# Layer norm, attention and a ternary gated MLP in one launch: store, attention and load order changed across five stages

**Profiler page.** One profiled execution on the slowest core, in us unless ns is written; L12 is line 12 of the kernel. 1 busy time (PEld: TensorE's weight loads), 2 busy tenths in 40 slices (PEclk: granted clock), 3 DMA queues, 4 the chain that ended last, 5 costly groups with the idle time before them and its releaser, 6 DMA issues.

```text
span 2853.6 us, 39681 instructions; the slowest of 8 cores (2803.7 to 2853.6 us)
## 1 busy us (share of the span) xinstructions
PE 2640.3 (93%) x12774; PEld 1217.2 (43%) x12774; DVE 1552.3 (54%) x1810; ACT 1274.4 (45%) x2019; POOL 214.6 (8%) x345
## 2 busy tenths in 40 slices
PE   4999999999899999999888888989899899968998
PEld 2444444444344444444333444434344344423443
DVE  6322445322477777877777777765333643436432
ACT  4323565533366676676655666544345211101111
POOL 0000000000000000000111111110000000000000
PEclk9789999999999999999999999999999999989999
DMA  9478989897478778876787777763762255584553
GB/s 291 154 223 255 288 267 288 281 286 234 127 200 227 228 230 229 233 222 179 219 223 241 227 235 235 225 219 107 243 224 96 97 158 175 162 263 137 163 160 108
DMA packets 174730, 596.32 MB, mean 209 GB/s; under 512 B 21184, under 2 KB 29632, under 8 KB 160192
## 3 DMA queue, kind: packets, MB, share of 16 engines
q1 hardware_dynamic: 142976, 488.89, 57.9%
q0 software_dynamic: 31552, 104.88, 10.1%
HBM read 488.83 MB, written 104.86 MB: 208 GB/s over the span
## 4 chain that ended last, share of the span: by engine, by line
PE 73%; DMA 10%; DVE 8%; issue 5%; ACT 2%; DVEq 1%; SPq 0%; POOL 0%; ACTq 0%; POOLq 0%
PE pu L600 24%; PE pf L689 23%; PE pya L762 10%; PE po L721 8%; PE pyc L762 5%; DMA s_q<-w3b 4%; PE pyb L762 2%; DMA w3f<-w 2%; DVE ring L1059 2%; DMA sres<-s_s 1%; DVE w3b L1183 1%; DVE hs L1141 1%; DVE ta L1135 1%; ACT w3b L920 1%; DVE tb L1135 1%
## 5 line engine op out<-in xcount | busy, mean ns | idle before, releaser
L689 PE MATMUL pf<-xn,ring 128*128 128x512 f16 x2816 | 647.1, 386 | 75.2 <-DVE ring L1059 40.6
L600 PE MATMUL pu<-xn,wq 128*128 128x512 f16 x3072 | 695.7, 391 | 7.7 <-ACT xn L820 5.4
L600 PEld LDWEIGHTS pu<-xn,wq 128*128 128x128 bf16 x3072 | 307.1, 100 | 390.1 <-issue 94.6
L689 PE MATMUL pf<-t,ring 128*128 128x512 f16 x2112 | 473.0, 382 | 0.0
L689 PEld LDWEIGHTS pf<-xn,ring 128*128 128x128 bf16 x2816 | 272.9, 99 | 415.4 <-issue 122.3
L762 PE MATMUL pya<-X,lb 128*128 128x512 f16 x1408 | 319.6, 385 | 42.0 <-DMA lb<-s_q 20.2
L1026 DVE CAST ev<-pu 128x512 bf16<-128x512 f32 x96 | 121.9, 1270 | 427.5 <-PE pu L600 427.5
L689 PEld LDWEIGHTS pf<-t,ring 128*128 128x128 bf16 x2112 | 206.0, 99 | 240.1 <-issue 7.2
L809 ACT CAST ev<-pu 128x512 bf16<-128x512 f32 x96 | 115.2, 1200 | 363.3 <-PE pu L600 363.3
L801 ACT ACTIVATE sgn<-wst,thr 128x1024 bf16<-128x1024 f32 x176 | 202.8, 1153 | 78.5 <-DVE ring L1059 64.8
L721 PE MATMUL po<-aoc,wo 128*128 128x512 bf16 x1024 | 223.5, 382 | 10.2 <-DMA aoc<-s_ao 8.8
(11 more groups left out here) (97 smaller groups left out, 2370.2 us busy)
## 6 DMA issues: line engine op xcount, KB each, us to landing
gx<-w SPq DMA_DIRECT2D x88, 1024.0 KB, 9.9
wst<-w SPq DMA_DIRECT2D x176, 512.0 KB, 6.0
w3f<-w SPq DMA_DIRECT2D x256, 352.0 KB, 4.8
lb<-s_q SPq DMA_DIRECT2D x64, 704.0 KB, 5.6
s_hid<-hs POOLq DMA_DIRECT2D x88, 256.0 KB, 4.7
s_q<-w3b POOLq DMA_DIRECT2D x128, 176.0 KB, 4.7
X<-s_hid SPq DMA_DIRECT2D x8, 2816.0 KB, 27.8
gx<-xt SPq DMA_DIRECT2D x16, 1024.0 KB, 11.5
```

The source lines that it names most:

```text
L600: mm = pe.matmul(out=pu[u % 6][:], lhsT=wq[b % RQ][:, i * 128:(i + 1) * 128], rhs=xn[:, i, tb * 512:(tb + 1) * 512], start=(i == 0), stop= ...
L689: mm = pe.matmul(out=banks(q, i, p)[:], lhsT=a_buf(q, USES[i])[:, b * 128:(b + 1) * 128], rhs=moving(i, p, b), start=(b == 0 and i in (A11 ...
```

**Starting point.**

- median of three runs: 2828.5 us (2827.79, 2828.5, 3156.12)
- the profiled execution's own time: 2855.09 us
- its span (slowest core): 2853.6 us
- spans of the cores: 2803.7 to 2853.6 us
- PE busy: 2640.3 us, 93%
- DVE busy: 1552.3 us, 54%
- ACT busy: 1274.4 us, 45%
- POOL busy: 214.6 us, 8%
- mean granted TensorE clock, slowest core: 0.966
- HBM: 208 GB/s over the span

**Computes.**

```python
def _quantize(w):
    gamma = jnp.mean(jnp.abs(w))
    return jnp.clip(jnp.round(w / (gamma + EPS)), -1.0, 1.0)

xn = _layernorm(x, axis=-1)                      # x: 16384 tokens x 2048
# attention: for each token, among its own 16 heads of 128
q, k, v = ((xn @ W.T).reshape(B, S, 16, 128) for W in (Wq, Wk, Wv))
scores = einsum('bshd,bsgd->bshg', q, k) / sqrt(128)
s = einsum('bshg,bsgd->bshd', softmax(scores), v).reshape(B, S, 2048) @ Wo.T
# MLP: w1, w2 are 5632 x 2048, w3 is 2048 x 5632
hidden = sigmoid(xn @ _quantize(w1).T) * (xn @ _quantize(w2).T)
g = silu(hidden @ _quantize(w3).T)
x = x + s * g
```

**Modification.** The diff does several things at once.

- First stage: the first five weight tiles instead of four run over each token block as it arrives; the loads of tokens and weights, the casts and the statistics are interleaved anew.
- Attention: a batch every fourth step from step 8 (before, every three or four from step 4); scores, mask and exponent come one step later each.
- w3: three buffers w3b instead of two, stored by SyncE instead of GpSimd, at the step of the piece. VectorE quantizes two of four left operands of the next row pair earlier in its step.
- Projection: the first three and the last three tiles of Wo run token block by token block.
- Way back: the right operands' sums start inside the projection; the order of rows turns back in the second half, so that row 7 keeps its left operands; a copy on ScalarE moves ahead of an activation; loads of residuals move ahead of those of left operands.

```diff
 def attention_steps():
-    for pair in range(NQD // 2):
-        steps += [14 * pair + e for e in ((1, 4, 8, 11) if pair < 11 else (1, 6, 11))]
-    return steps[1:NBAT + 4]
+    return [8 + 4 * k for k in range(NBAT + 3)]
 def qkv_units():
-    first = [(b, tb) for tb in range(NB) for b in range(4)]
-    return first + [(b, tb) for b in range(4, NQKV) for tb in range(NB)]
+    first = [(b, tb) for tb in range(NB) for b in range(5)]
+    return first + [(b, tb) for b in range(5, NQKV) for tb in range(NB)]
 def o_units():
-    first = [(j, tb) for j in range(3) for tb in (0, 1)] + [(j, tb) for j in range(3) for tb in (2, 3)]
-    return first + [(j, tb) for j in range(3, KD) for tb in range(NB)]
+    return ([(j, tb) for tb in range(NB) for j in range(3)] + [(j, tb) for j in range(3, KD - 3) for tb in range(NB)]
+            + [(j, tb) for tb in range(NB) for j in range(KD - 3, KD)])
...
+def back_row(u):
+    return u if u < 8 else 15 - u
 def back_slots():
...
+        if u == UN // 2:
+            slots.append(o)
+            continue
...
-    w3b = [at(f"w3b{i}", 199 * K + 8 * W3C + i * 2 * W3C, [128, W3C], BF16) for i in range(2)]
+    w3b = [at(f"w3b{i}", (199 * K + 8 * W3C, 199 * K + 10 * W3C, 126 * K)[i], [128, W3C], BF16) for i in range(3)]
...
# SyncE, first loads
-        for t in range(1, 4):
-            load_x(t)
+        load_x(1)
         load_tile(0)
+        load_x(2)
+        load_x(3)
+        load_tile(1)
         load_x(4)
-        load_tile(1)
         load_x(5)
+        load_tile(2)
...
# SyncE, step n (the same store is taken out of GpSimd's program, where it stood at step n with r = n - 1 - W3Q0)
+            r = n - W3Q0
+            if 0 <= r < NP3:
+                sp.wait_ge(sQ3, r + 1)
+                sp.dma_start(out=d_q3[r // W3N, :, (r % W3N) * W3C:(r % W3N + 1) * W3C], in_=w3b[r % 3][:]).then_inc(sQ3S[r % 3], 16)
...
# SyncE, ahead of the way back
-                load_left(0, "A12")
...
         load_left(0, "A11")
-        sp.wait_ge(sOU, len(UO))
         load_left(0, "A21")
         load_left(0, "A22")
+        sp.wait_ge(sOU, len(UO))
+        load_left(0, "A12")
...
# SyncE, way back: residual loads first, then
-                    load_left(u + 1, ("A21", "A22", "A11", "A12")[i])
+                if u == 7 and i < 4:
+                    sp.wait_ge(sY, 7 * u + i + 1)
+                    load_operand(1, (C12, C22, C11, C21)[i], (0, 1, 4, 5)[i])
+                elif u + 1 < UN and i < 4:
+                    sp.wait_ge(sY, 7 * u + i + 1)
+                    if i < 3:
+                        sp.wait_ge(sSB, 4 * left_set(u) + (3 if i == 0 else 4))
+                    load_left(u + 1, ("A21", "A22", "A11", "A12")[i])
...
# TensorE
-            if n - 1 in ev_at and ev_at[n - 1] < NBAT:
-                scores(ev_at[n - 1])
+            if n - 2 in ev_at and ev_at[n - 2] < NBAT:
+                scores(ev_at[n - 2])
...
# ScalarE
-                if r >= 2:
-                    act.wait_ge(sQ3S[r % 2], 16 * (r // 2))
-                act.sign(out=w3b[r % 2][:], in_=w3f[r % 2][:], bias=thr[2][:]).then_inc(sQ3G, 1)
+                if r >= 3:
+                    act.wait_ge(sQ3S[r % 3], 16 * (r // 3))
+                act.sign(out=w3b[r % 3][:], in_=w3f[r % 2][:], bias=thr[2][:]).then_inc(sQ3G, 1)
...
-            if n - 3 in ev_at and ev_at[n - 3] < NBAT:
-                exp_batch(ev_at[n - 3])
+            if n - 4 in ev_at and ev_at[n - 4] < NBAT:
+                exp_batch(ev_at[n - 4])
...
                 elif i == S2_T2:
-                    act.wait_ge(sYA, 3 * u + 1)
-                    act.activation(out=ya[:], in_=ya[:], func=Act.Silu, scale=0.5).then_inc(sG, 1)
                     act.wait_ge(sY, 7 * u + 3)
                     if u > 0:
                         act.wait_ge(sOUT, 4 * (u - 1) + 3)
                     act.copy(out=yb[:], in_=pya[u % 2][:]).then_inc(sYC, 1)
+                    act.wait_ge(sYA, 3 * u + 1)
+                    act.activation(out=ya[:], in_=ya[:], func=Act.Silu, scale=0.5).then_inc(sG, 1)
...
# VectorE
+            elif i >= 5 and q + 1 < NQD:
+                quant(q + 1, i - 3)
...
-            if i in (0, 1, 5, 6) and q + 1 < NQD:
-                quant(q + 1, {0: 0, 1: 1, 5: 2, 6: 3}[i])
+            if i in (0, 1) and q + 1 < NQD:
+                quant(q + 1, i)
...
+            if u in (56, 58):
+                right_sums(0, (u - 56) // 2)
...
-        right_sums(0, 0)
+        right_sums(0, 2)
+        right_sums(0, 3)
         left_sum(0, 0)
-        right_sums(0, 2)
         left_sum(0, 1)
```

More of the change, by code:

```diff
@@ L84, with left_set @@
 USES = {A11_B11: MK_A11, A12_B21: MK_A12, S2_T2: MK_S2, S1_T1: MK_S1, S3_T3: MK_A21, S4_B22: MK_S4, A22_T4: MK_A22}
+def back_row(u):
+    return u if u < 8 else 15 - u
+def left_set(u):
+    return u if u < 8 else u - 1
 def back_slots():
-    slots = [dict(A11=0, A12=5, A21=1, A22=2, S1=3, S2=6, S4=4)]
+    slots = [dict(A11=0, A12=1, A21=5, A22=6, S1=2, S2=3, S4=4)]
     for u in range(1, UN):
         o = slots[-1]
+        if u == UN // 2:
+            slots.append(o)
+            continue
         slots.append(dict(A21=o["A11"], A22=o["A12"], A11=o["S2"], A12=o["S1"], S1=o["A21"], S2=o["S4"], S4=o["A22"]))
@@ L166, in build_program @@
     wo = [at(f"wo{i}", (120, 124, 199)[i] * K, [128, D], BF16) for i in range(3)]
-    ssb = [at(f"ssb{i}", (176, 203, 187)[i] * K, [128, T], BF16) for i in range(3)]
+    ssb = [at(f"ssb{i}", (176, 193, 203)[i] * K, [128, T], BF16) for i in range(3)]
     XB = HK * 512 * 2
@@ L240, in build_program @@
     sQ3G, sQ3 = mksem("q3_sign"), mksem("q3")
-    sQ3S = [mksem(f"q3_st{i}") for i in range(2)]
+    sQ3S = [mksem(f"q3_st{i}") for i in range(3)]
     sAOL = [mksem(f"ao_ld{i}") for i in range(NB)]
@@ L315, in hs_block, with late_tile @@
         return 4 * (q // 2) + c
+    def late_tile(u):
+        t = 4 + 4 * (u // 5) + u % 5
+        return t if u % 5 < 4 and t < NT else None
     def gam_range(n):
-        if n < 4 or n > 43:
+        if n < 5 or n > 43:
             return range(0)
-        return range((n - 4) * 88 // 40, (n - 3) * 88 // 40)
+        return range((n - 5) * 88 // 39, (n - 4) * 88 // 39)
     def ev_aps(u):
@@ L368, in sp_program @@
         sp.dma_start(out=ident[:], in_=d_id).then_inc(sCST, 16)
-        for t in range(1, 4):
-            load_x(t)
+        load_x(1)
         load_tile(0)
+        load_x(2)
+        load_x(3)
+        load_tile(1)
         load_x(4)
-        load_tile(1)
         load_x(5)
+        load_tile(2)
         load_x(6)
-        load_tile(2)
         load_x(7)
         load_tile(3)
-        for t in range(8, 12):
-            load_x(t)
+        load_x(8)
+        load_x(9)
         load_tile(4)
-        for t in range(12, 16):
+        for t in range(10, 16):
             load_x(t)
         sp.dma_start(out=ones[:], in_=d_ones).then_inc(sCST, 16)
-        for n in range(4, NQKV):
-            if n > 4:
-                load_tile(n)
+        for n in range(5, NQKV):
+            load_tile(n)
             for g in gam_range(n):
@@ L419, in load_w3 @@
             sp.dma_start(out=w3f[r % 2][:], in_=d_w3[j, :, p * W3C:(p + 1) * W3C]).then_inc(sW3L[r % 2], 16)
-        load_half(2 * NQKV + 4)
-        load_half(2 * NQKV + 5)
+        for h in range(2 * NQKV + 4, 2 * NQKV + 8):
+            load_half(h)
         for b in range(2):
@@ L474, in sp_program @@
                     sp.wait_ge(sHS[i], 16 * len(range(i, 2 * NQD, NHS)))
-                for i in range(2):
-                    sp.wait_ge(sQ3S[i], 16 * NP3 // 2)
+                for i in range(3):
+                    sp.wait_ge(sQ3S[i], 16 * len(range(i, NP3, 3)))
                 load_operand(0, C12, 2)
-                load_left(0, "A12")
             elif h == W_O + 9:
@@ L551, in pool_program @@
                 store_hid(q, {2: C11, 5: C22, 6: C12}[i])
[L552 to L555, removed]
             for b in range(NA):
@@ L589, in qkv_unit @@
             b, tb = UQ[u]
-            if u < 16:
+            if u < 20:
                 pe.wait_ge(sXN, 8 * (tb + 1))
@@ L605, in pe_program @@
             transpose_tile(t)
-        for u in range(16):
+        for u in range(20):
             qkv_unit(u)
-            if u + 4 < NT:
-                transpose_tile(u + 4)
-        for u in range(16, len(UQ)):
+            if late_tile(u):
+                transpose_tile(late_tile(u))
+        for u in range(20, len(UQ)):
             if u == len(UQ) - 12:
@@ L696, in pe_program @@
                 attention(ev_at[n])
-            if n - 1 in ev_at and ev_at[n - 1] < NBAT:
-                scores(ev_at[n - 1])
+            if n - 2 in ev_at and ev_at[n - 2] < NBAT:
+                scores(ev_at[n - 2])
             if n == W3S0 - 1:
-                assert n not in ev_at and n - 1 not in ev_at
+                assert n - 3 in ev_at
                 k = max(ev_at[m] for m in ev_at if m < n)
@@ L767, in left_loads @@
     def left_loads(u, n):
```

(100 more changed lines are left out.)

42 lines of the change are left out of this document (18 added, 24 removed).

**Predicted.** TensorE, busy 2640 of 2854 us, was taken as the bound, so only its gaps and clock could give time. Terms of 45, 8, 25, 7 and 3 us made 88, 80 kept: 2748 us, range 2715 to 2795.

**Outcome.** Run time went down by 3.7%.

The changed kernel takes 2727.33 us (median, lowest 2724.23) against 2834.08 us for the kernel before (lowest 2827.79). The ratio is 0.9627, 95% interval 0.9588 to 0.9666, which is 106 us less (2726.30 against 2831.98 us, the means of the executions compared). The time lies within the stated range, and the gain is 26 us beyond the 80 us that the prediction kept.

What follows compares the result with a forecast made beforehand.

Steps and rivals of the forecast that it cites:

- the 80 us that the prediction kept: Whole kernel: the predicted gain, 80 us kept of a sum of 88 us.
- 45 us for the second stage: Where w3 is quantized: 45 us gained of TensorE's 65.9 us waiting for quantized blocks (40.6) and ScalarE's copy (25.3).
- it halved the wait for the quantized blocks: Where w3 is quantized: this 40.6 us wait goes only in part, since w3f keeps two buffers and loads take 4.5 us.
- feared that it would make the loads late and cost 20 us: Stores on SyncE: loads behind them land later, ScalarE is held; edges' gain lost and 20 us more, 2850 us.
- 3 us with either sign: Kernel start: fifth tile fills a little of the 24.7 us token wait, first token tiles queue behind weights; 3 us.
- taken as 8 us: Projection: starts with three units on block 0, so the 8.8 us wait for aoc goes, say 8 us.
- 25 us at its start: Way back, start: operands loaded and summed before the projection ends; waits of 20.2 and 9.7 us fall to some 5.
- 7 us at its middle: Way back, middle: row 7 keeps its left operands, so loads and four sums drop out; 7 us.
- The deduction of 8 us for what might return: Whole sum: 88 us cut to 80, since shorter gaps can return as SyncE queue waits or a lower granted clock.

**Why the prediction was right, and where its steps missed.**

The forecast was 2748 us, 80 us less than before; measured were 2727.33 us, 106 us less (ratio 0.9627, 0.9588 to 0.9666). The direction, the stage with the largest gain and its main mechanism were right: where w3 is quantized, ScalarE stood behind the stores of two buffers (w3b), and what came behind it in its order came late. Several terms of the sum were not right, and the total came out near because their errors partly cancelled. "Second stage" below is the one that multiplies by w1 and w2 and quantizes w3 beside it; its times are means over the eight cores.

**The main cause.** The third buffer w3b is the largest single part. With the stores on GpSimd in both kernels, the second stage took 1222.9 us with two buffers and 1188.9 us with three, 34 us less. The rest was found by putting things back into the changed kernel. With two buffers and the stores on GpSimd the second stage took 1222.9 us instead of 1192.5 us, and the kernel 2752.39 us; with the old attention steps put back as well, 1240.7 us and 2769.73 us; before the change the stage took 1258.2 us. So 48 of the 66 us of this stage belong to the buffer and the attention's places together (30 and 8 us if undone alone, 10 us only together).

**The other 17.5 us.** About 8 us of them stand at the start of the stage. Before, SyncE waited 21.9 us for a store of v, and two loads of w1 and w2 stood behind this wait, so that TensorE waited 7.6 to 9.3 us, once, on every core; the change issues these loads first, and the wait is gone. This is read from the traces; no run put the old order back alone. For the other 9 us one edit is left, a move in VectorE's order that quantizes two left operands earlier. What it is worth beside the old buffers is not shown: where w3 is quantized, TensorE waited 75.1 us with it and 71.1 us without it on core 4, with two buffers and the old attention steps in both. With the third buffer in place and the move undone, the stage took 1187.8 us, 5 us less, so there it is worth nothing.

**The step that missed: 45 us for the second stage.** The prediction counted two waits of TensorE, 40.6 us for the quantized blocks and 25.3 us for ScalarE's copy of the attention result, and took 45 us of these 65.9. The stage gave 66 us. The step had three faults. First, it halved the wait for the quantized blocks because the loads of w3f, with two buffers, would hold ScalarE next. They do, and yet the wait shrank to 1.8 us: on core 4 from 1290 to 1840 us, ScalarE's waits ahead of the signs of w3 went from 178.9 us to 134.2 us, and VectorE's wait for these signs, before and then after, from 118.2 to 74.4 us:

```profile
DVE w3b L1183 <- ACT w3b L920: 118.2, 61, 5.7
```

```profile
DVE w3b L1210 <- ACT w3b L942: 74.4, 52, 5.1
```

Second, it put the wait for the quantized blocks down to the stores. With the stores freed by the third buffer and only VectorE's quantizing late again, this wait was 34.6 us on core 4, as large as the 33.0 us of before, and the stage was no longer for it. So the move in VectorE's order, to which the prediction gave no term, took the name of the wait away, and the buffer took the time. Third, two names of waits were taken for the whole cost. Before, TensorE waited 101 us in this stage on the slowest core in all (40.6, 25.3, 20.5, 13.2 and smaller ones), and after 51 us; the 20.5 us, for ScalarE's copy of a product, hold the 9.3 us at the start of the stage and were in no term. Its matmuls for w1 and w2 were also busy 10.3 us less (1120.1 and 1109.8 us).

**The store on SyncE.** The prediction gave it no term of its own and feared that it would make the loads late and cost 20 us. It cost little at most: with three buffers and the stores on GpSimd the second stage took 1188.9 us, 3.6 us less than with the stores on SyncE.

**The start of the kernel, taken as 3 us with either sign.** It gave 9.8 us, and 10.6 us came back with the old first stage (four weight tiles first, the old order of loads and casts). The step looked at the wait for the normalised tokens, which stayed (24.7 us before, 29.2 us after), and not at the gaps of TensorE between 40 and 110 us. With five tiles first, TensorE was busy 77.1 us of the 80 us from 40 us on, with four 67.0 us (core 4), and the granted clock from 40 to 80 us was 1.00 instead of 0.91.

**The projection, taken as 8 us.** It gave 5.7 us. The wait for the attention result shrank from 8.8 to 2.3 us on the slowest core, and 3.8 us of waits for the copies out of the projection's buffers came new.

**The way back, taken as 25 us at its start and 7 us at its middle.** It gave 22.6 us in all, and the largest wait was put in the wrong place. The 20.2 us wait for left operands did not stand at the start but at the middle, where the right operands are loaded anew. TensorE's waits before, slowest core, first 2249 to 2340 us, then 2500 to 2620 us:

```profile
PE pya L762 <- ACT y L1002: 9.7, 1, 9.7
PE pya L762 <- DVE lb L1302: 4.0, 1, 4.0
```

```profile
PE pya L762 <- DMA lb<-s_q: 20.2, 1, 20.2
PE pya L762 <- DVE X L1270: 6.3, 2, 3.7
PE pyb L762 <- DMA lb<-s_q: 3.4, 1, 3.4
```

After, the middle (2400 to 2500 us) waits for the right operands themselves:

```profile
PE pya L778 <- DMA X<-s_hid: 12.6, 1, 12.6
PE pyc L778 <- DVE X L1297: 6.1, 1, 6.1
PE pyb L778 <- DMA X<-s_hid: 2.8, 1, 2.8
```

The change keeps row 7's left operands there, and the wait is now for the loads of the right ones: 31.5 us of waits at the middle became 21.5 us. On core 0 the start is worth about 12 us: 191 matmuls ran in the first 60 us of the stage before, 202 in the first 50 us after. The other 7 of that core's 19 us fall behind it, at the middle. This division of the way back is read from the two traces alone; no run undid one part of it.

**Together.** The terms of the sum (45, 8, 25, 7, 3) made 88 us; measured are 66, 6, 12, 7 to 10 and 10 us. The second stage and the start of the kernel were short by 28 us, and the projection and the start of the way back long by 15 us, which by luck hid half of it. The deduction of 8 us for what might return made the rest of the miss.

**What to carry to other kernels.**

Here ScalarE, in order, waited for the last reader of a buffer, and everything behind it came late; one more small buffer (1.4 KB of a partition) was worth 34 us. Once it was there, the queue that drains it made 3.6 us, the place of VectorE's quantizing 4.7 us, and the places of the attention 8.2 us. A load that stands in a queue behind another that must wait is late by that wait: two loads of weights behind the first one of q cost every core about 8 us, once. The name of TensorE's wait tells who came last and not what made the whole chain late: with one reordering undone the wait for the quantized blocks went from 1.8 to 34.6 us, and the stage became no longer (1187.8 against 1192.5 us). Before a single large wait is placed in a sum, its time in the span has to be read, not only its line.

**What the runs showed of the hardware.**

In the profiled execution of before, cores 2 and 3 ran from about 50 to 220 us at a granted clock of mostly 0.76 to 0.81, though TensorE was busy without a gap from 120 us on, as on the other cores, whose granted clock was 1.00 there. A value of 1.00 is 2.4 GHz; 0.81 lies between that level and the lower one, 1.2 GHz. Core 3, then core 4, from 160 to 180 us and from 220 to 240 us (columns: stretch, its length, PE, PEld, DVE, ACT, POOL, granted clock, DMA share, GB/s):

```profile
160.00:180.00 20.00, 20.00 (x78) 8.31 (x77) 4.27 (x4) 4.96 (x6) 0.00 (x0) 0.81 0.57 193
...
220.00:240.00 20.00, 20.00 (x93) 9.00 (x92) 5.75 (x4) 7.45 (x9) 0.00 (x0) 0.99 0.65 220
```

```profile
160.00:180.00 20.00, 20.00 (x95) 9.03 (x94) 4.97 (x5) 7.44 (x9) 1.69 (x1) 1.00 0.78 243
...
220.00:240.00 20.00, 20.00 (x95) 9.01 (x94) 6.44 (x5) 7.45 (x9) 1.69 (x1) 1.00 0.85 276
```

Core 3 issued 78 matmuls in 20 us instead of 95, and the first stage ended 28.7 us later on these two cores than on the others (757.0 against 728.3 us). They are the two slowest of this execution; the slowest of the other six took 2829.7 us, 102 us more than the changed kernel's slowest. The Trainium skill, "TensorE: Matmul & The Clock Gate", section "Seeing it yourself", describes a limit on the current that takes a whole die to 13/16 of the clock while several of its cores run dense matmuls. The size agrees (0.81). The rest does not: two cores of the die had it and two had not, it ended while the load went on, and in the profiled executions of before and after, with TensorE busy for 93 to 95% of the slowest core's span, the eight cores had a mean granted clock of 0.965 to 0.989. What starts it was not tried.
